# A new order of the steps in each body of a windowed attention, with normalisation on one engine

## What was changed

The step of TensorE turns the probabilities first, then the rows of the body ahead; two banks of values come before the scores. VectorE normalises in all four runs. GpSimd begins the x of a body only when the body two ahead of it has been normalised. ScalarE copies the first bank of values out before it takes the exponentials. The counts on `h_read` are offset by two, so that the first steps can be part of the loop, of which two fewer are written out.

```diff
+H0 = 2
...
@@ xt_body(pool, u)
+            if u >= 2:
+                pool.wait_ge(S["norm_done"], u - 1)
             for f in range(2):
...
@@ gpsimd, loop over the bodies v
-                if norm_on_pool(v):
-                    norm(pool, v)
                 if v + 2 < ALL:
                     xt_body(pool, v + 2)
...
@@ turn_rows(u, par, layer, features)
-                if isinstance(u, int) and u < 2:
-                    pe.wait_ge(S["ctx_ev"], 32)
-                if not isinstance(u, int) or u >= 2:
-                    pe.wait_ge(S["h_read"], u - 1)
+                pe.wait_ge(S["h_read"], u + 1)
...
@@ step(u, par, layer, features)
+                if not isinstance(u, int) or u >= 0:
+                    turn_probs(u, par)
                 if not isinstance(u, int) or u >= 1:
                     turn_rows(u - 1, 1 - par, at(u - 1), features)
-                if not isinstance(u, int) or u >= 0:
-                    turn_probs(u, par)
-                if not isinstance(u, int) or u + 2 < ALL:
-                    scores(u + 2, par, at(u + 2))
                 if not last:
                     nxt = at(u + 1)
                     values(u + 1, 1 - par, nxt, 0)
                     values(u + 1, 1 - par, nxt, 1)
+                if not isinstance(u, int) or u + 2 < ALL:
+                    scores(u + 2, par, at(u + 2))
                 if not isinstance(u, int) or u >= 0:
                     attend(u, par, at(u))
...
@@ TensorE, the order of the steps
-            for u in range(3):
-                step(u, u % 2)
-            steps(3, BODIES - 3)
+            pe.wait_ge(S["ctx_ev"], 32)
+            step(0, 0)
+            steps(1, BODIES - 3)
...
@@ ScalarE, loop over the bodies u
+                    values_out(u + 1, 0)
                     exponentials(u + 1)
-                    values_out(u + 1, 0)
                     values_out(u + 1, 1)
...
@@ VectorE, sums(u)
-                if not norm_on_pool(u):
-                    dve.wait_ge(S["recip_ready"], u + 1)
-                    V.tensor_tensor(pr, pr, rsum[:, par, 1, :].unsqueeze(2).broadcast_to([P, 16, TROWS]), ALU.mult)\
-                        .then_inc(S["norm_done"], 1)
+                dve.wait_ge(S["recip_ready"], u + 1)
+                V.tensor_tensor(pr, pr, rsum[:, par, 1, :].unsqueeze(2).broadcast_to([P, 16, TROWS]), ALU.mult)\
+                    .then_inc(S["norm_done"], 1)
```

More of the change, by code:

```diff
@@ L749, in batch_features @@
                 pe.wait_ge(S["feat_ready"], b + 1)
-                pe.wait_ge(S["h_read"], BODIES * (b + 1) + 2)
+                pe.wait_ge(S["h_read"], BODIES * (b + 1) + 2 + H0)
                 for k in range(NBLK):
@@ L1166, in centre_out @@
                 if r >= 2:
-                    act.wait_ge(S["h_read"], BODIES * (r - 1))
+                    act.wait_ge(S["h_read"], BODIES * (r - 1) + H0)
                 cols = 512 if layer or not h else 512 - HALF
@@ L1401, in _ @@
             V.memset(small[:, 8:9], -0.5)
-            V.memset(small[:, 9:10], 0.0)
+            V.memset(small[:, 9:10], 0.0).then_inc(S["h_read"], H0)
             V.memset(cnt, 0.0)
@@ L1636, in post @@
                     .then_inc(S["h_read"], 1)
-                dve.wait_ge(S["h_read"], u + 1)
+                dve.wait_ge(S["h_read"], u + 1 + H0)
                 tail = t == BODIES - 1
```

## What the kernel has to compute

```python
g = concat([centre, neigh - centre])          # 4 orderings of the points, window of k = 10, total = 512
qh = x.astype(float16).reshape(B * N, k, 8, 64)
scores = einsum('bihd,bjhd->bhij', qh, qh) / 8
attn = softmax(scores, axis=-1)
out = einsum('bhij,bjhd->bihd', attn, qh).reshape(B * N, k, total)
h = W_conv @ (out @ W_lin.T + b_lin)          # W_conv1 or W_conv2
h = leaky_relu(instance_norm(h)); feats = h.max(axis=-1)
```

## The kernel as it stood

| what | before |
|---|---|
| median of 3 runs | 1415.86 us |
| profiled execution, its own time | 1416.47 us |
| its span in the profile | 1414.6 us |
| TensorE (PE) busy | 1213.7 us, 86% of the span |
| VectorE (DVE) busy | 702.7 us, 50% |
| ScalarE (ACT) busy | 525.8 us, 37% |
| GpSimd (POOL) busy | 408.7 us, 29% |
| 280 to 340 us (first layer): PE, DVE, POOL busy | 44.61, 51.90, 47.16 of 60 us |
| 700 to 760 us (second layer): PE, DVE, POOL busy | 56.83, 45.64, 34.78 of 60 us |

### One profiled run, no edit

How to read it: one execution, slowest core, us unless ns; L and a number is a source line. 1 busy time by engine, 2 the same in 40 slices (tenths; PEclk the granted TensorE clock), 3 DMA queues, 4 the chain that set the end, 5 groups by cost and what they waited for, 6 DMA issues and landing times.

```text
span 1414.6 us, 53845 instructions
## 1 busy us (share of the span) xinstructions
PE 1213.7 (86%) x24161; PEld 780.9 (55%) x24161; DVE 702.7 (50%) x1729; ACT 525.8 (37%) x1110; POOL 408.7 (29%) x404
## 2 busy tenths in 40 slices
PE   3999968777577777888998697899899999999996
PEld 1444435565465666776786244445677774444543
DVE  4598963587767777887775332100344440100202
ACT  0452112355334545675775013011455550011420
POOL 0274713584368435843553001000000000000100
PEclk9999988599779979999999899999999999999997
DMA  8121211001010101020003374376100006777560
GB/s 353 43 78 44 69 39 37 11 14 34 2 48 17 34 12 41 18 63 2 0 0 120 123 283 176 135 290 231 61 1 1 1 1 229 263 296 285 192 238 15
DMA packets 22755, 137.89 MB, mean 97 GB/s; under 512 B 4784, under 2 KB 9776, under 8 KB 15488
## 3 DMA queue, kind: packets, MB, share of 16 engines
q1 hardware_dynamic: 17328, 127.58, 24.4%
q0 software_dynamic: 5328, 8.95, 1.9%
HBM read 130.72 MB, written 5.80 MB: 97 GB/s over the span
## 4 chain that ended last, share of the span: by engine, by line
PE 62%; DVE 13%; issue 11%; POOL 9%; ACT 4%; DMA 1%; DVEq 0%; POOLq 0%; ACTq 0%
PE ps_s L709 8%; PE ps_o L852 7%; PE ps_s L852 6%; PE ps_s L1003 4%; PE ps_pt L731 4%; POOL arena L461 4%; PE ps_vh L916 3%; PE ps_s L916 3%; PE ps_vh L1039 3%; PE ps_o L1039 2%; PE ps_pt L1028 2%; POOL sorted_d L428 2%; PE ps_s L689 2%; DVE arena L1504 2%; PE ps_vh L576 2%
## 5 line engine op out<-in xcount | busy, mean ns | idle before, releaser
L709 PE MATMUL ps_s<-wph,arena 64*30 64x64 f16 (+1 forms) x11264 | 174.2, 214 | 22.2 <-issue 15.0
L1177 ACT ACTIVATE arena<-ps_s 128x512 f32<-128x512 f32 x264 | 149.4, 596 | 100.5 <-PE ps_s L709 98.4
L709 PEld LDWEIGHTS ps_s<-wph,arena 64*30 64x30 f16 x11264 | 148.8, 97 | 43.3 <-issue 34.4
L428 POOL DMA_INDIRECT sorted_d<-arena,rowidx x128 | 128.3, 1003 | 33.6 <-issue 33.3
L484 POOL TENSOR_TENSOR small<-small 128x1 f32<-128x1 f32 (+1 forms) x11 | 6.1, 559 | 446.6 <-DVE small L1392 427.3
L461 POOL TENSOR_TENSOR arena<-arena 128x480 f16<-128x480 f32 (+1 forms) x88 | 95.7, 1103 | 97.7 <-PE ps_s L709 97.2
L731 PE MATMUL ps_pt<-arena 128*30 128x64 f32 (+1 forms) x2816 | 89.9, 267 | 24.7 <-issue 23.5
L461 POOL TENSOR_TENSOR arena<-ring 128x480 f16<-128x480 f32 (+1 forms) x88 | 92.9, 1078 | 42.1 <-PE ps_s L709 41.9
L852 PE MATMUL ps_o<-ring,arena 128*128 128x512 f32 x208 | 94.8, 610 | 0.3 <-ACT arena L1228 0.3
L852 PE MATMUL ps_s<-ring,arena 128*128 128x512 f32 x208 | 92.9, 600 | 0.0
L731 PEld LDWEIGHTS ps_pt<-arena 128*30 128x30 f32 x2816 | 65.5, 118 | 36.5 <-issue 29.4
(11 more groups left out here) (340 smaller groups left out, 2138.7 us busy)
## 6 DMA issues: line engine op xcount, KB each, us to landing
ring<-in_wstream SPq DMA_DIRECT2D x50, 2048.0 KB, 8.7
ring<-in_wstream SPq DMA_DIRECT2D x4, 1024.0 KB, 7.7
arena<-keys_d POOLq DMA_DIRECT2D x2, 2048.0 KB, 9.6
arena<-feat_d SPq DMA_DIRECT2D x10, 256.0 KB, 3.7
ring<-feat_d SPq DMA_DIRECT2D x10, 256.0 KB, 5.4
vals<-in_wstream SPq DMA_DIRECT2D x1, 2048.0 KB, 19.3
arena<-in_wstream SPq DMA_DIRECT2D x1, 2048.0 KB, 25.2
sorted_d<-arena,rowidx POOLq DMA_INDIRECT x128, 2.2
```

The costliest lines, as they stand in the source:

```text
L428: pool.indirect_dma_start(out=sorted_d[r], out_offset=bass.IndirectOffsetOnAxis(ap=rowidx[:, col:col + 1], axis=0), in_=fn[:, k, 64 * b:64 ...
L709: mm = nc.tensor.matmul(bank[32 * qd:32 * qd + TROWS, jj * O:(jj + 1) * O], xt[q, par, k, TROWS * a:TROWS * (a + 1)], wph[layer][q, k, hl, :],
L1177: nc.scalar.activation(y_sb[:, u % 2, 512 * i:512 * i + 512], y_bank[i % 2], ACT.Copy, scale=1.0 / WSCALE)\
```

## On the chip

The edit saved 1.7% of the run time.

| what | before | after |
|---|---|---|
| median | 1416.48 us (4 runs, 1410.46 to 1418.62) | 1390.45 us (4 runs, 1390.08 to 1391.11) |
| ratio to before | | 0.9826 (95% interval 0.9802 to 0.9849) |
| span in the profile | 1414.6 us | 1388.6 us |
| TensorE busy | 1213.7 us | 1199.1 us |
| VectorE, ScalarE, GpSimd busy | 702.7, 525.8, 408.7 us | 701.3, 519.4, 382.2 us |

The four times of before are the three of the first measurement and one taken beside the changed kernel. The whole gain lies in the 88 bodies. ScalarE copies the turned probabilities out once a body, and from one such start to the next is the time of a body. From the first start to the last, before took 546.49 us and after 520.42 us, 26.07 us less, and the first start lies at 231.65 and at 231.91 us.

The account below looks back on a forecast made before the run. From about 250 to 780 us no engine was taken as full, TensorE leading. A third of its 61.1 us of idle time, some 21 us, off 1416.48 us gave 1395 us; range 1376 to 1414.

Parts of the forecast that it names:

- The idle time before four kinds of TensorE's matmuls, 61.1 us: TensorE's waits before both forms of row turns (17.5 + 13.8 us), mask matmuls (18.3) and scores (11.5); the new order attacks all.
- a third of the 61 us: The share of TensorE's idle time in the bodies that the prediction took as gained, some 21 us.
- x's wait keeps it apart from the multiply: GpSimd's x waits for VectorE's normalisation, so the multiply beside it should take its undisturbed 0.66 us instead of 1.49.
- VectorE gets to 53 of 60 us in the wide layer: VectorE's 45.64 of 60 us plus 7.5 for about 11 normalisations; nearly the bound there, with little left to win.
- The loop over VectorE and ScalarE: Slower case: the loop sets the pace, 0.3 us more on 88 bodies, about 1427 us; chance of over 0.5% slower 0.12.

## Review

### Why the prediction was right, and where its sum was off

The forecast was 1395 us, faster by 21 us of 1416; the time is 1390.45 us, 26 us less. Direction and size held.

**The main cause.** The bodies take 26.07 us less, and 16.4 us of that lie in the first of the four runs of bodies. They come from the new order of the steps together with the new loop: with the normalisation as before (GpSimd in the fourth run, x without a wait) and nothing else undone, the first run took 124.32 us, against 124.77 with the full change and 141.20 before. But that kernel loses most of it again elsewhere. Its third run took 156.14 us, against 147.78 before and 144.67 with the full change, and the kernel as a whole 1408.41 us, a ratio of 0.9962 to before. What holds the gain is the rule that GpSimd's x (neighbour minus centre, which the next scores are made from) waits for VectorE's normalising multiply. With the rule alone taken out the kernel took 1405.13 us, 14.7 us more than with it. In that trace a multiply that takes 0.66 us alone took up to 3.19 us beside GpSimd's subtraction, and in the third run TensorE waited 14.5 us for multiplies, where it waits 2.7 us with the rule.

The two parts are worth more together than one by one. The old order with VectorE normalising throughout and x waiting took 1407.94 us, 0.9955; with the 0.9962 of the new order and loop alone that makes two gains of 0.4%, 0.8% in all, and the change has 1.7% (0.9826). In the old order the longest multiply took 1.52 us and TensorE waited for one of them, 4.1 us; the new order puts the multiply straight in front of what TensorE does next, and without the rule its clashes with x are longer too. The new loop was not tried on the old order, so how much of the first 0.4% is the loop's stays open.

**Where the rest of the gain is from.** With the steps 0 to 2 written out as before (1394.46 us in all), the first five bodies of the first run took 39.55 us instead of 32.18; before they took 40.86. With the rows turned first, a repeated body of the narrow layer took 0.35 us more (1394.97 us in all). With the scores ahead of the values the wide layer took 9.9 us more over its two runs (1398.11 us in all). The four losses from the full change, about 4.0, 4.5, 7.7 and 18.0 us (the last with x's wait and VectorE's part in the fourth run undone together), add up to 34 us, more than the 26 us of the gain: the parts overlap and can't be added.

**The forecast point by point.**

- *The idle time before four kinds of TensorE's matmuls, 61.1 us, shrinks by a third, and that is the gain.* The mechanism was half right and the accounting off. The row turns' 31.3 us went to 1.2 us. But the matmuls of the scores wait 29.4 us instead of 11.5, mostly with no other engine named, and the mask matmuls kept 18.7 us, so the four kinds still wait 49.3 us. The turn of the probabilities, which had waited 4.1 us and stood in no term, waits 28.8 us. In the windows of the four runs, all idle time of TensorE fell by 12 us only. The term that was mis-sized is "a third of the 61 us" as the whole of the gain. The other 14.1 us came from a term that the sum did not have: TensorE's busy time in the bodies fell from 433.4 to 419.2 us, half of it in the first run, where its granted clock rose from 0.79 to 0.89. The rest is at least in part short pauses inside groups of matmuls, which the profile counts as busy. With one term too large and one left out, the total fitted better than its parts, and that much was luck.
- *x's wait keeps it apart from the multiply, 1.49 us become 0.66.* Right (678 ns in the mean, two of 88 still near 1.5 us), but named in passing and given no time of its own, though the gain hangs on it. Its price was not to be had from the old trace, where multiplies of 882 ns in the mean held TensorE up once, for 4.1 us; removing the wait from the new kernel cost 14.7 us.
- *VectorE gets to 53 of 60 us in the wide layer and little is left to win there.* (Its 11 multiplies of 0.66 us make 7.3 us, not the 7.5 of the sum.) It got to 56.53 of 60, since the bodies run faster, and TensorE to 59.14 of 60. A body went from 4.92 or 5.42 us to 4.76 or 4.95. TensorE, not VectorE, is the bound there, and 5.2 us were won in the fourth run.
- *The loop over VectorE and ScalarE might set the pace and cost 0.3 us a body.* The loop does set it in the repeated bodies of the first run: TensorE waits for the multiply in each, 5.7 us in ten bodies. It closes at 4.50 to 4.57 us, and the old bodies took 4.75 to 5.17, so it did not turn the sign.
- *Not in the forecast: two steps fewer written out.* The diff has them, the sum did not; they are 7.4 of the 8.7 us that the first five bodies gained.
- *Not in the forecast: two of four runs that gain little, 1.3 and 3.1 us.* In bodies 5 to 14 of the second run, 56.16 us before and 56.44 after, GpSimd has three scatters beside each x, and so it has in the third run. The timeline of GpSimd after, in that stretch:

```profile
401.44 2.02 POOL L464 TENSOR_TENSOR arena<-ring 128x480 f16<-128x480 f32 x2
403.63 0.98 POOL L429 DMA_INDIRECT sorted_d<-arena,rowidx  x1 [0.17 <-issue]
404.92 1.00 POOL L429 DMA_INDIRECT sorted_d<-arena,rowidx  x1 [0.30 <-issue]
406.22 0.96 POOL L429 DMA_INDIRECT sorted_d<-arena,rowidx  x1 [0.30 <-issue]
407.20 2.01 POOL L464 TENSOR_TENSOR arena<-ring 128x480 f16<-128x480 f32 x2
```

From one x to the next are 5.76 us with no wait for another engine. That is GpSimd's own pace, above the 4.5 us of the loop; so an order on TensorE should not change it. This is read from the trace and was not tried by an experiment.

### What to carry to other kernels

When steps are moved so that an engine waits less, ask which operation becomes the last link, and whether anything beside it can stretch that operation; a clash that cost nothing in the old order may eat the gain of the new one. So try an order together with the waits that protect it, and not each alone. And compare busy time beside idle time: TensorE's busy time holds short pauses between matmuls and stretches at the lower clock, and here more than half of what the bodies won, 14.1 of 26 us, was busy time.

### What the runs showed of the hardware

- **VectorE's multiply beside GpSimd's subtraction.** The multiply alone takes 0.66 us; with x's wait taken out it took up to 3.19 us, while x itself stayed at 2.0 us for its two parts. GpSimd's indirect scatter beside the multiply (547.62 us beside 547.82 us, in the trace of the full change) left it at 0.66 us. The Trainium skill, "SBUF — State Buffer", section "SBUF: two separate sides", says that VectorE and GpSimd share a pair of ports under an exclusive lock, that a VectorE operation with two SBUF inputs takes part in it against a GpSimd operation that reads SBUF, that the one that starts first holds the pair, and that the other is blocked for the whole instruction. The trace of the kernel before agrees: at 319.51 us, 0.06 us behind the start of x, the multiply was held (1.49 us), and at 327.63 us, 0.25 us ahead of x, it took its 0.66 us and x took 2.28 us instead of 2.0. It differs in one case: in the kernel without x's wait a multiply's record starts first (542.87 against 543.44 us) and it is the multiply that is held, through both parts of x, until 0.53 us behind the second. In each of the ten such multiplies of 2.9 us and more in the two kernels without x's wait, one of GpSimd's scatters was already under way when the multiply's record began. Why that matters stays open.
- **Instructions met for the first time.** In the first run, a body cost 6.1 to 9.5 us when TensorE met its instructions for the first time and 4.5 to 5.3 us in the loop that repeats, with stops of 0.5 to 3.1 us inside a group of matmuls that no engine ends. The granted clock of such a stretch was 0.58 to 0.79, and 0.96 to 1.00 in the repeated bodies behind it: matmuls after those stops ran at 1.2 GHz in part. The Trainium skill, "Runtime: NRT & Kernel Launch", section "Instruction fetch mechanics", says that the cost of streaming a long program, block by block, is mostly hidden and that kernels prefer full unrolling where possible. The runs here differ on the second, since writing out two steps more cost 7.4 us in the first five bodies; that the stops are waits for instructions is likely, but the profile names nothing for them.
